# A three-layer interaction network and its top layers on one core: programs without loops, top layers in the rotating banks, other turns for the first layer

**Profile.** The page is one execution under the profiler, slowest core; times in us unless marked ns, Lnnn a source line. Parts: engine busy times, 40 slices in busy tenths (PEclk is TensorE's granted clock), DMA queues, the critical chain, the costliest instruction groups (busy, mean ns, idle before and its releaser), DMA issues.

```text
span 1422.7 us, 23869 instructions
## 1 busy us (share of the span) xinstructions
PE 1329.0 (93%) x5200; PEld 959.7 (67%) x5200; DVE 987.4 (69%) x2466; ACT 947.6 (67%) x3330; POOL 981.0 (69%) x871
## 2 busy tenths in 40 slices
PE   1899999999999999989899999999999999899999
PEld 0576767767777666667676776666777676666676
DVE  2578778787357776877626786777880877678780
ACT  1577777787267776767627786676771777677781
POOL 7687778777447777777635777687771777677560
PEclk9999999999999999999999999999999999999998
DMA  5522222222022221222202222122220222221000
GB/s 164 180 67 66 67 67 66 66 66 65 7 63 65 52 55 34 64 65 66 66 5 62 66 66 65 17 56 63 66 66 5 63 67 67 67 64 48 21 3 1
DMA packets 136590, 83.39 MB, mean 59 GB/s; under 512 B 98546, under 2 KB 103730, under 8 KB 136243
## 3 DMA queue, kind: packets, MB, share of 16 engines
q1 hardware_dynamic: 126162, 79.78, 19.4%
q0 software_dynamic: 10240, 2.64, 2.2%
q10 hardware_dynamic: 96, 0.05, 0.0%
HBM read 75.85 MB, written 3.94 MB: 56 GB/s over the span
## 4 chain that ended last, share of the span: by engine, by line
PE 70%; ACT 12%; issue 8%; DVE 6%; POOL 2%; DMA 1%; ACTq 1%; DVEq 0%; SPq 0%; POOLq 0%
PE y_ps L410 15%; PE y_ps L414 15%; PE y_ps L411 15%; PE x_ps L388 12%; ACT sums L551 9%; PE gram_ps L472 5%; DVE sums L649 4%; PE gram_ps L422 4%; POOL rows L326 2%; DVE pairs L627 2%; ACT xa_ps L529 1%; ACT gram L557 1%; PE gram_ps L395 1%; PE y_ps L466 1%; PE y_ps L465 1%
## 5 line engine op out<-in xcount | busy, mean ns | idle before, releaser
L551 ACT ACTIVATE sums<-y_ps,x0t 128x128 f32<-128x128 f32 x3072 | 867.6, 397 | 324.3 <-PE y_ps L414 298.7
L346 POOL TENSOR_TENSOR sums<-sums 128x512 f32<-128x512 f32 x512 | 661.3, 1292 | 341.5 <-ACT sums L551 328.9
L649 DVE SCALAR_TENSOR_TENSOR sums<-y_ps,x0t,sums 128x128 f32<-128x128 f32 x2048 | 576.5, 346 | 351.0 <-PE y_ps L414 323.5
L410 PE MATMUL y_ps<-k_hi,x_hi 128*128 128x512 f32 x1280 | 624.2, 488 | 18.5 <-ACT sums L551 18.0
L414 PE MATMUL y_ps<-k_hi,x_lo 128*128 128x512 f32 x1280 | 509.0, 398 | 0.0
L411 PE MATMUL y_ps<-k_lo,x_hi 128*128 128x512 f32 x1280 | 508.6, 397 | 0.0
L326 POOL DMA_INDIRECT rows<-in_tables,idx x320 | 311.4, 973 | 59.5 <-issue 29.8
L410 PEld LDWEIGHTS y_ps<-k_hi,x_hi 128*128 128x128 f32 x1280 | 242.3, 189 | 129.7 <-issue 51.3
L411 PEld LDWEIGHTS y_ps<-k_lo,x_hi 128*128 128x128 f32 x1280 | 243.2, 190 | 103.6 <-issue 53.5
L388 PE MATMUL x_ps<-pairs,w 120*128 120x512 f32 x448 | 239.2, 618 | 71.3 <-DVE pairs L627 71.1
L414 PEld LDWEIGHTS y_ps<-k_hi,x_lo 128*128 128x128 f32 x1280 | 242.1, 189 | 57.7 <-DVE x_lo L631 0.3
(11 more groups left out here) (34 smaller groups left out, 211.6 us busy)
## 6 DMA issues: line engine op xcount, KB each, us to landing
pairs<-x_rows SPq DMA_DIRECT2D x224, 240.0 KB
xa<-x_rows SPq DMA_DIRECT2D x32, 240.0 KB
rows<-in_tables,idx POOLq DMA_INDIRECT x320
blocks<-x0t SPq DMA_DIRECT2D x256, 10.0 KB
x_rows<-rows SPq DMA_DIRECT2D x192, 20.0 KB, 1.6
gram<-in_k_t SPq DMA_DIRECT2D x1, 2560.0 KB, 11.8
x<-x_rows SPq DMA_DIRECT2D x32, 80.0 KB
k_sb<-in_k_t SPq DMA_DIRECT2D x1, 2560.0 KB
```

The lines of the kernel that those rows point to most:

```text
L346: nc.gpsimd.tensor_tensor(sums[:, p, 1], sums[:, p, 1], sums[:, p, place(s)], ALU.add).then_inc(terms_added, 1)
L410: nc.tensor.matmul(ps[:, :], x1_hi[:, e, n], k1_hi[:, k], start=True, stop=False)
L551: ins = nc.scalar.activation(weighted[:, o], y[:, o], ACT.Copy, scale=x0t[:, e, j, m:m + 1])
L649: ins = nc.vector.scalar_tensor_tensor(acc[:, o], y[:, o], x0t[:, e, j, m:m + 1], acc[:, o], ALU.mult, ALU.add)
```

**Starting point.**

- time, median of 3 runs (lowest to highest): 1425.34 us (1422.56 to 1426.18)
- profiled execution: its time, its span: 1424.52 us, 1422.7 us
- TensorE matmul, busy: 1329.0 us (93% of the span)
- VectorE busy: 987.4 us (69%)
- ScalarE busy: 947.6 us (67%)
- GpSimd busy: 981.0 us (69%)
- mean granted TensorE clock: 0.987
- chain that ended last: PE 70%, ACT 12%, issue 8%, DVE 6%, POOL 2%

**Task.**

```python
# e: 1024 x 40 x 16, looked up; k0: 128 x 40 x 40, k1 and k2: 128 x 128 x 40
x, outputs = e, []
for k in (k0, k1, k2):
    x = jnp.einsum('bhd,bmd,ohm->bod', x, e, k)
    outputs.append(jnp.sum(x, axis=-1))
h = jnp.concatenate([jnp.concatenate(outputs, axis=1), dense_ctx], axis=1)
h = jnp.maximum(h @ W_top1 + b_top1, 0.0)     # 400 x 512
h = jnp.maximum(h @ W_top2 + b_top2, 0.0)     # 512 x 256
y = h @ W_top3                                # 256 x 1
```

**Modification.** Four things change together. All loops go: each engine's program is written out for the 32 groups, with numbers in place of registers in waits and addresses. The third and dense layers no longer run in one piece: each of their 8 results (z2, four h1, two h2, out) takes the next of the five rotating banks, after the chunks 16, 18 to 21, 26, 27 and 31 of the group that follows the 8 groups, and ScalarE takes them out in the same order. h1, h2 and z2 get memory of their own, so they no longer lie in `gram`. The first layer's turns on TensorE move from chunks 6, 8, 12, 15, 20, 22, 25 to 7, 12, 14, 17, 22, 24, 27; the pair products' places on VectorE stay. Also the next dense inputs are loaded by the sync engine's queue in place of ScalarE's.

The diff, cut to its core:

```diff
 XA_SLOT = 1
 PAIR_SLOTS = [2, 7, 9, 12, 17, 19, 22]
-P_SLOTS = [6, 8, 12, 15, 20, 22, 25]
+P_SLOTS = [7, 12, 14, 17, 22, 24, 27]
 X1_SLOT_SCA, X1_SLOT_VEC, Z0_SLOT_VEC = 30, 34, 37
-MLP_TILE = 1
 
 SUM_AT = 4
 GRAM_AT = 4
 X0T_TILE = 3
 X0T_AT = TB * (M + 1)
 LOOKUPS = [2, 4, 4]
-FREE = 4
+
+
+Z2_SLOT = 16
+H1_SLOTS = [18, 19, 20, 21]
+H2_SLOTS = [26, 27]
+OUT_SLOT = 31
+NH1, NH2 = H1 // 128, H2 // 128
+
+
+def top_after(g, s):
+
+    if g == 0 or g % QG:
+        return []
+    q = g // QG - 1
+    made = [("z2", q, 0)] if s == Z2_SLOT else []
+    made += [("h1", q, o) for o in range(NH1) if s == H1_SLOTS[o]]
+    made += [("h2", q, o) for o in range(NH2) if s == H2_SLOTS[o]]
+    return made + ([("out", q, 0)] if s == OUT_SLOT else [])
+
+
+
+MADE = []
+for _g in range(NG):
+    for _s in range(NY):
+        MADE += [("y", _g, _s)] + top_after(_g, _s)
+MADE += [("z2", NQ - 1, 0)] + [("h1", NQ - 1, o) for o in range(NH1)]
+MADE += [("h2", NQ - 1, o) for o in range(NH2)] + [("out", NQ - 1, 0)]
+PLACE = {w: u for u, w in enumerate(MADE)}
+
+
+def by_vec(what):
+    return what[0] == "y" and SLOTS[what[2]] == "V"
+
+
+
+TAKEN = {w: n + 1 for n, w in enumerate(w for w in MADE if by_vec(w))}
+TAKEN.update({w: n + 1 for n, w in enumerate(w for w in MADE if not by_vec(w))})
...
-        h1, h2 = gram[:, 0:H1 // 128, :], gram[:, H1 // 128:(H1 + H2) // 128, :]
-        z2 = gram[:, (H1 + H2) // 128, :]
+        h1, z2 = sb("h1", [128, NH1, QB]), sb("z2", [128, QB])
+        h2 = [z2[:, :], h1[:, 0, :]]
...
-        def all_pairs(engine, pair):
-            pair(0, 0)
-            with engine.Fori(0, QG // 2 - 1) as p:
-                pair(p * 2 + 2, p * 2 + 2)
-            with engine.Fori(0, NQ - 2) as q:
-                pair(q * QG + QG, 0, q)
-                with engine.Fori(0, QG // 2 - 1) as p:
-                    pair(q * QG + QG + p * 2 + 2, p * 2 + 2)
-            pair(NG - QG, 0, NQ - 2)
-            with engine.Fori(0, QG // 2 - 2) as p:
-                pair(NG - QG + p * 2 + 2, p * 2 + 2)
-            pair(NG - 2, QG - 2)
+        def dmas(g, n):
+
+            return (g // 2 + 1) * n * 16
+
+        def bank_of(what):
+            return y_ps[PLACE[what] % YB]
+
+        def wait_taken(engine, what):
+            engine.wait_ge(taken_vec if by_vec(what) else taken_sca, TAKEN[what])
...
+            def wait_bank(what):
+                if PLACE[what] >= YB:
+                    wait_taken(pe, MADE[PLACE[what] - YB])
+
...
-            def second_layer(g, e, s):
-
+            def second_layer(g, s):
                 j, c = divmod(s, NC)
                 if s == 0:
                     pe.wait_ge(x1_hi_ready, g + 1)
-
-                before = (s - YB) % NY
-                mine, used = (VEC, y_used_vec) if SLOTS[before] == "V" else (SCA, y_used_sca)
-                last_group = len(mine) if s < YB else 0
-                pe.wait_ge(used, g * len(mine) - last_group + mine.index(before) + 1 + FREE)
-                ps, n, k = y_ps[s % YB], slice(j * 128, (j + 1) * 128), slice(c * MC * O, (c + 1) * MC * O)
-                nc.tensor.matmul(ps[:, :], x1_hi[:, e, n], k1_hi[:, k], start=True, stop=False)
-                nc.tensor.matmul(ps[:, :], x1_hi[:, e, n], k1_lo[:, k], start=False, stop=False)
+                wait_bank(("y", g, s))
+                ps, n, k = bank_of(("y", g, s)), slice(j * 128, (j + 1) * 128), slice(c * MC * O, (c + 1) * MC * O)
+                nc.tensor.matmul(ps[:, :], x1_hi[:, g % 2, n], k1_hi[:, k], start=True, stop=False)
+                nc.tensor.matmul(ps[:, :], x1_hi[:, g % 2, n], k1_lo[:, k], start=False, stop=False)
                 if s == 0:
                     pe.wait_ge(x1_lo_ready, g + 1)
-                nc.tensor.matmul(ps[:, :], x1_lo[:, e, n], k1_hi[:, k], start=False, stop=True).then_inc(y_made, 1)
...
+            def third_layer(q):
+                wait_bank(("z2", q, 0))
+                pe.wait_ge(gram_kept, (q + 1) * QG * NT)
+                zp = bank_of(("z2", q, 0))[:, 0:QB]
+                for m in range(M):
+                    ins = nc.tensor.matmul(zp, k2_sb[:, m, :], gram[:, m, :], start=m == 0, stop=m == M - 1)
+                ins.then_inc(made, 1)
+
+            def open_h1(q, o):
+                f, hp = slice(o * 128, (o + 1) * 128), bank_of(("h1", q, o))[:, 0:QB]
+                wait_bank(("h1", q, o))
+                pe.wait_ge(dense_loaded, q * 16 + 16)
+                nc.tensor.matmul(hp, w1_sb[:, 0, f], z0[:, q * QB:(q + 1) * QB], start=True, stop=False)
+                nc.tensor.matmul(hp, w1d_sb[:, f], dense_sb[:, :], start=False, stop=False)
+
+            def h1_of_z1(q, o):
+                nc.tensor.matmul(bank_of(("h1", q, o))[:, 0:QB], w1_sb[:, 1, o * 128:(o + 1) * 128], gram[:, M, :],
+                                 start=False, stop=False)
+
+            def close_h1(q, o):
+                wait_taken(pe, ("z2", q, 0))
+                nc.tensor.matmul(bank_of(("h1", q, o))[:, 0:QB], w1_sb[:, 2, o * 128:(o + 1) * 128], z2[:, :],
+                                 start=False, stop=True).then_inc(made, 1)
+
+            def h2_matmul(q, o, i):
+                ins = nc.tensor.matmul(bank_of(("h2", q, o))[:, 0:QB], w2_sb[:, i, o * 128:(o + 1) * 128], h1[:, i, :],
+                                       start=i == 0, stop=i == NH1 - 1)
+                if i == NH1 - 1:
+                    ins.then_inc(made, 1)
+
+            def make_out(q):
+                wait_bank(("out", q, 0))
+                for i in range(NH2):
+                    wait_taken(pe, ("h2", q, i))
+                    ins = nc.tensor.matmul(bank_of(("out", q, 0))[0:1, 0:QB], w3_sb[:, i:i + 1], h2[i],
+                                           start=i == 0, stop=i == NH2 - 1)
+                ins.then_inc(made, 1)
...
+            def group(g):
                 for s in range(NY):
                     j, c = divmod(s, NC)
-                    second_layer(g, e, s)
+                    second_layer(g, s)
                     if c == GRAM_AT:
-                        if more and j == X0T_TILE:
-                            pe.wait_ge(x_loaded, g * 16 + 32)
-                        if mlp is not None and j == MLP_TILE + 1:
-                            pe.wait_ge(y_out_ready, mlp + 1)
                         if j > 1:
-                            gram_of_tile(even, e, j - 2)
-                        elif after_first(g):
-                            gram_of_tile(even - 2 + 2 * e, 1 - e, j + 2)
-                        if more and j == X0T_TILE:
+                            gram_of_tile(g, j - 2)
+                        elif g > 0:
+                            gram_of_tile(g - 1, j + 2)
+                        if g + 1 < NG and j == X0T_TILE:
+                            pe.wait_ge(x_loaded, (g + 2) * 16)
                             transpose_x0()
-                    if mlp is not None and s == (MLP_TILE + 1) * NC - 1:
-                        third_layer(mlp)
-
-                        pe.wait_ge(y_used_vec, g * NV + sum(v <= s for v in VEC) + FREE)
-                        pe.wait_ge(y_used_sca, g * NS + sum(v <= s for v in SCA) + FREE)
-                        first_mlp_parts(mlp)
-                        rest_of_mlp(mlp)
-                    if more and s in P_SLOTS:
+                    if g + 1 < NG and s in P_SLOTS:
                         first_layer(g + 1, P_SLOTS.index(s))
...
+                    for kind, q, o in top_after(g, s):
+                        if kind == "z2":
+                            if q == 0:
+                                pe.wait_ge(late_loaded, 7 * 16)
+                            third_layer(q)
+                        if kind == "h1":
+                            open_h1(q, o)
+                            h1_of_z1(q, o)
+                            close_h1(q, o)
+                        if kind == "h2":
+                            wait_bank((kind, q, o))
+                            wait_taken(pe, ("h1", q, NH1 - 1))
+                            for i in range(NH1):
+                                h2_matmul(q, o, i)
+                        if kind == "out":
+                            make_out(q)
+
             pe.wait_ge(small_loaded, 32)
...
-            all_pairs(pe, pair)
-            gram_of_tile(NG - 2, 1, 2)
-            pe.wait_ge(y_used_vec, NG * NV + FREE)
-            pe.wait_ge(y_used_sca, NG * NS + FREE)
-            first_mlp_parts(NQ - 1)
-            gram_of_tile(NG - 2, 1, 3)
+            for g in range(NG):
+                group(g)
+            gram_of_tile(NG - 1, 2)
+            for o in range(NH1):
+                open_h1(NQ - 1, o)
+            gram_of_tile(NG - 1, 3)
             third_layer(NQ - 1)
-            rest_of_mlp(NQ - 1)
+            for o in range(NH1):
+                h1_of_z1(NQ - 1, o)
+            for o in range(NH1):
+                close_h1(NQ - 1, o)
+            for i in range(NH1):
+                wait_taken(pe, ("h1", NQ - 1, i))
+                for o in range(NH2):
```

(269 more changed lines are left out.)

121 lines of the change are left out of this document (28 added, 93 removed).

**Estimate beforehand.** The prediction took TensorE to bound the loop, resting only where it waits. From 1425 us it took 39 for the turns and 27 for the gaps and added 4 for the top layers: 1363 us, range 1346 to 1392.

**After the run.** Faster: a run takes 5.3% less time than it did.

The changed kernel takes 1349.36 us (1347.42 to 1349.93, 4 runs), against 1425.76 us before, timed beside it: a ratio of 0.9465, 95% interval 0.9446 to 0.9484. The forecast was 1363 us, 1346 to 1392. In the profiled executions the span fell from 1422.7 to 1347.0 us.

What follows compares the result with a forecast made beforehand.

Steps and rivals of the forecast that it cites:

- The turns: First-layer turns on TensorE, five chunks behind their product's slot: the wait in each group goes, 31 x 1.25 = 39 us off.
- No new waits for banks: TensorE's second layer: most of the 18.0 us of waits for banks go along with the loop gaps.
- the case "between": ScalarE and VectorE, little ahead of TensorE, turn half of the removed waits into bank waits: 1382 us; no chance given.
- The gaps: Six "issue" gaps on ScalarE at loop returns, 31 us above usual: without loops, 27 of the 31 go.
- The rival: Gaps are instruction loading; written-out programs load more, every group could get 4 us: adds 58, 1483 us; slower 0.06.
- The top layers: Third layer close behind keeping its last gram on ScalarE: 1.3 us at each of three places, 4 us added.

**Why the prediction was right, and where it was too small.**

The main cause of the outcome is idle time of TensorE taken away in two places: a wait for a pair product in every group, and gaps at the returns of ScalarE's loops, with TensorE's lower clock behind most of them. With only the first layer's turns moved the kernel took 1384.37 us (ratio 0.9721), with only the loops written out 1393.35 us (0.9802), with both 1348.86 us (0.9476), and the full change has 1349.36 us (0.9465). The third part, the top layers in the rotating banks, makes no difference that can be measured.

**The turns: right, and mis-sized by some 6 us.** The prediction took the 1.27 us that TensorE waited for a pair product in each group, as 1.25 x 31 = 39 us. The time of a group of 32 rows fell by 1.50 us, 45 us over 30 groups. The page counts the wait from the modelled end of the matmul ahead. Matmuls overlap: in the stream the next one starts 0.23 us after the last one's start, though that one is shown as 0.40 us long. From start to start the turn came at 777.66 - 775.99 = 1.67 us before and 0.23 us after, 1.44 us less. The matmuls of before ahead of that turn (which starts at 777.66 us) and behind it:

```profile
775.99 0.40 PE L414 MATMUL y_ps<-k_hi,x_lo 128*128 128x512 f32 x1
...
778.22 0.79 PE L410 MATMUL y_ps<-k_hi,x_hi 128*128 128x512 f32 x1
```

The chunk behind it then started 0.56 us after the turn, where it is 0.46 in the stream; that gives 1.54 us, close to the 1.50 of the group.

**No new waits for banks: right.** It was the case "between" (1382 us) that ScalarE and VectorE, with little slack, would turn half of the gain into waits for banks. With the turns alone moved, the waits for banks were 18.8 us, before 18.0, all at loop returns. With the loops gone too there are none.

**The gaps: right in kind, mis-sized by 4 us.** The prediction kept back 4 of 31 us, without a reason; all 31.5 went. They lie at the returns of ScalarE's loops: with these alone written out, the kernel took 1397.77 us, and the one group that stayed long (by 7.1 us, of which an estimated 3 are the lower clock) has a stop of 4.42 us on VectorE at the return of the outer loop. What the prediction counted as gaps is not idle time alone: it has no term for the clock, and the granted clock fell in five of the six groups (0.92 to 0.96 over their lengths), some 12 us of the 31.5 by estimate. These came back with the gaps. The rival, that a written-out program loads more instructions and stops more often, falls: it does load more (one instruction queue 0.67 MB, before 0.34 MB), and no plain group is longer than the others. What the engine does in a gap is told only by what goes with it. ScalarE's timeline before, at the return into group 16 and at one of the first loop's returns:

```profile
693.02 2.21 ACT L551 ACTIVATE sums<-y_ps,x0t 128x128 f32<-128x128 f32 x8
699.94 2.18 ACT L551 ACTIVATE sums<-y_ps,x0t 128x128 f32<-128x128 f32 x8 [4.71 <-issue]
```

```profile
271.55 4.29 ACT L551 ACTIVATE sums<-y_ps,x0t 128x128 f32<-128x128 f32 x16
```

At the first, the DMA view of 693 to 700 us has two packets of an instruction queue; at the second, that of 271.6 to 278.6 us has none. All six returns with a gap have one to three in such a stretch of 7 us; of the first loop's two returns, which have no gap, one has none and one has one. The Trainium skill (Runtime: NRT & Kernel Launch, section "Instruction fetch mechanics") says that a taken branch to code outside the small window of loaded instructions must fetch it by DMA before execution goes on. The rows agree with that, but no run here sets the branch apart from the load, so it is not shown. Why the first loop returned without a gap stays open.

**The top layers: too dear.** The prediction added 4 us for a wait behind the last gram at three places. The wait is there (up to 1.0 us each), and with the rest of the spreading it costs 0.94 us a place, 2.8 us. What it missed is the end of the kernel, where each matmul group waits for its own bank and not for all five. With loops written out, turns moved and the top layers in one piece, 10.76 us lay between the next-to-last gram and the third layer, in the changed kernel 6.91. Only 0.97 us of that are the banks: with the loops written out alone, the same end in one piece took 7.88 us at the full clock, and the rest is the lower clock of that one execution. The times with and without the spread (1349.36 and 1348.86 us) cannot be told apart.

**Not foreseen:** TensorE reaches the first group's gram before its blocks have been loaded and waits 2.4 us once, and its granted clock falls to 0.50 behind that wait; the first group takes 2.4 us more.

The sum went wrong by 14 us, all to one side: 62 us forecast, 76 measured. Some 6 us of it are the turns, 4 the gaps and 5 the top layers with the end (-4 forecast, +1 measured, of which some 3 are the clock at the end), less the 2 of the first group; the rest is the start and rounding.

**What to carry to other kernels.**

When one engine is 93% busy, list its waits by how often they come: a wait of 1.3 us in every group is worth more than a large one that comes once, and it goes by setting the taker as far behind the maker's slot as the buffers between them let it run ahead (here five chunks, the only distance that was tried). Take the price of such a wait from start to start of instructions, against the same place in an undisturbed stretch, not from the idle time shown. In a program with loops, compare equal iterations first: gaps at loop returns show as a few iterations that are longer, and if another engine's return lies at the same place, it appears only when the first is gone. And before two versions of a stretch are compared, compare the clock that each was granted there: one trace each can differ by more than the change.

**What the runs showed of the hardware.**

The price of a loop return differs: none at two returns of the first loop, 3.9 to 7.4 us at the six others. Part of that price is the clock of TensorE. The windows of the kernel before (us; busy of PE, PEld, DVE, ACT, POOL; granted clock; DMA) show it for two groups with a return, and then for shorter stretches:

```profile
607.30:649.62 42.32, 37.79 (x148) 26.52 (x147) 30.60 (x77) 29.08 (x104) 30.34 (x28) 1.00 0.21 56
...
877.16:921.72 44.56, 40.27 (x148) 27.94 (x147) 30.67 (x77) 29.10 (x104) 30.39 (x28) 0.92 0.20 53
```

```profile
660.00:700.00 40.00, 37.04 (x147) 26.46 (x145) 29.14 (x73) 26.04 (x94) 31.35 (x28) 1.00 0.25 64
701.00:707.00 6.00, 5.86 (x12) 3.91 (x13) 4.70 (x10) 5.07 (x19) 3.08 (x3) 0.50 0.05 6
...
618.00:623.00 5.00, 2.79 (x9) 1.46 (x9) 2.73 (x9) 3.82 (x15) 1.38 (x2) 1.00 0.19 34
```

```profile
973.60:977.00 3.40, 3.29 (x6) 1.50 (x5) 3.40 (x6) 3.30 (x13) 2.26 (x3) 0.50 0.05 5
```

Of the six groups one kept its clock (1.00); the others have 0.92 to 0.96, which on their lengths of 42 to 74 us is an estimated 12 us in all.

After a wait of 2.84 us at one return the granted clock was 0.50, the lower of the two levels (1.2 and 2.4 GHz), for 6 us, and matmuls started 0.43 us apart, not 0.23. At another return, with waits of 0.78 and 1.37 us, it stayed at 1.00; at a third, with shorter waits of 0.73 and 0.93 us, it fell to 0.50. At the end of the kernel with the top layers in one piece, after the same wait of 0.8 us followed by small matmuls, it fell in four of the five traces and stayed at 1.00 in the one with the loops alone written out. So the length of the waits alone does not tell here whether the clock falls.
